# Graph attention on one core: the last row tile's transfers in two pieces, and four PSUM banks for the scores

## Chip, cores, metric

One core of a Trainium2 chip. The metric is device time in microseconds of one execution; the kernel before has three timed runs. Engines by their short names: PE = TensorE, DVE = VectorE, ACT = ScalarE, POOL = GpSimd, SP = SyncE, which issues all DMA transfers of this kernel.

## The reference

x has 3327 rows of 512, adj is 3327 x 3327 with zeros and ones, the weights are 512 x 512.

```python
q = x @ W_q.T + b_q;  k = x @ W_k.T + b_k;  v = x @ W_v.T + b_v
z = scale * (q @ k.T) * adj
z = jnp.where(z == 0.0, -10000.0, z)
attn = softmax(z, axis=1)
x = layernorm(x + relu(attn @ v))
```

## The kernel before

The 3327 rows are cut into 26 row tiles of 128 (TILES); the last one, tile 25, has 127 rows (LAST_ROWS). The columns of the scores are cut into 7 blocks (BLOCKS): six of 512 and one of 255. All large products are made of three products in half precision (a high and a low half of each operand), so `product` issues three matmuls for each chunk of 128 (lines 643 to 645).

A preparation (up to about 120 us) loads x chunk by chunk and transposes it on PE, makes V, and multiplies the weights into A, so that the scores are G times the transposed x, with G made of A and x for two tiles at a time (`g_columns`). Then the tiles are worked in pairs, each pair in 14 steps j (STEPS): steps 0 to 6 are the blocks of the even tile, 7 to 13 those of the odd one. Every engine runs the same list of steps in an order written out by hand, pairs 0 and 1 unrolled, pairs 2 to 11 in a loop, pair 12 (tiles 24 and 25) and two draining pairs unrolled. Later stages of a tile run in later steps, by lags: the exponentials 7 steps behind the scores, the transposition of the probabilities 8, the product with V 14, the end of the tile (normalisation, store) 21.

For one block the order is: PE `scores` (line 728) writes a score bank; DVE `fill_scores` (L520, L524) takes it out, adds r, multiplies by the adjacency block, which ACT `scale_adj` (L383 by way of `copy`, L317) has scaled in place, and marks zeros; DVE takes the minimum (L531). A tile later: ACT takes the exponentials (L390) and the high halves (L317), DVE the low halves (L543) and transposes in squares of 32 (L551); SP moves the squares that leave the diagonal with 12 DMAs for each of two groups of blocks (`move_squares`, L263), DVE copies the diagonal ones (L564); PE `times_v` multiplies with V. Tile t's adjacency rows are loaded (`load_adj`, L242) when the scores of tile t - 2 are all taken, into the buffer that these left. In SP's list this load stands behind the moves of the second group of squares. ACT's order within a step is: exponentials, high halves, `scale_adj` of the tile one ahead, then the square of the deviations (L402) where there is one.

The score banks are two of the eight PSUM banks, used in turn; PE waits before block s until DVE has taken block s - 2:

```python
score_bank, t_bank, o_bank, g_bank = bank[0:2], bank[2:4], bank[4:6], bank[6:8]
deviations = t_bank[0]
if b == 0:
    pe.wait_ge(g_low, t + 1)
wait(pe, scores_taken, s - 1)
```

`g_low` is counted up by DVE's `take_g` (L506), which writes the low half of G of a tile. For an odd tile it stands in DVE's list in step 4, behind the diagonal copies and ahead of `fill_scores` of step 5. `t_bank` (two banks) is used by the transposes of x in the preparation; later `deviations`, the output of the square that only its sum is wanted of, lies in the first of them. `c_rows` is an SBUF tile that `dot_r` reads in the preparation.

Four transfers of tile 25 have 127 rows: the first load of x (`load_chunk`), the second load of x for the residual (`load_residual`, both L206), the adjacency rows (L242) and the store of the output (`store`, L254). Each raises its semaphore by 16.

Of the kernel before, what the change touches and what calls it, by code (L numbers as in the profile page):

```python
# [27 lines left out]
P = 128  # L28


def graph_attention_kernel(nc, x, adj, w_q, b_q, w_k, b_k, w_v, b_v, out):
# [3 lines left out]
    N, D = x.shape  # L35
    KD = D // P
    TILES = -(-N // P)
    LAST_ROWS = N - (TILES - 1) * P
# [29 lines left out]
    KAPPA = 1.0 / (math.sqrt(D) * FILL * G_SCALE)  # L68
    P_SHIFT = 13 * math.log(2.0)
    EPS = 1e-5  # L70

    ctx = ExitStack()
    with ctx:
# [52 lines left out]
        WvT = probs[1][:, 0:KD * D].bitcast(f16).rearrange("p (k h n) -> p k h n", k=KD, h=2)  # L126

        bank = [ctx.enter_context(nc.psum_tensor(f"bank{i}", [P, BLK], f32)) for i in range(8)]
        score_bank, t_bank, o_bank, g_bank = bank[0:2], bank[2:4], bank[4:6], bank[6:8]
        deviations = t_bank[0]  # L130
        w_bank = score_bank + g_bank


        wk_loaded, biases_loaded, bv_loaded = (sem(n) for n in ("wk_loaded", "biases_loaded", "bv_loaded"))
# [56 lines left out]
        def softmax_blocks(p, j, lag):  # L191

            t, odd, i = tile_of(p, j, lag)
            return t, odd, SOFTMAX[i] if exists(t) and i < len(SOFTMAX) else ()

        def exists(t):

            return t is not None and (not isinstance(t, int) or t < TILES)


        @block.sync
        def _(sp):
            def load_x(t, odd, rows, free_after):
                for semaphore, count in free_after:
                    wait(sp, semaphore, count)
                sp.dma_start(x_in[odd][0:rows, :], x[bass.ds(t * P, rows), :]).then_inc(x_loaded[odd], 16)  # L206

            def rows_of(t):
                return LAST_ROWS if isinstance(t, int) and t == TILES - 1 else P

            def load_chunk(c, odd):

                load_x(c, odd, rows_of(c), [(x_transposed, c - 1), (r_dot, c - 1)])

            load_chunk(0, 0)
            sp.dma_start(bk_cols[:, :], b_k.rearrange("(k p) -> p k", p=P),
                         allow_slow_non_contiguous=True).then_inc(biases_loaded, 16)
            sp.dma_start(bq_cols[:, :], b_q.rearrange("(k p) -> p k", p=P),  # L220
                         allow_slow_non_contiguous=True).then_inc(biases_loaded, 16)
            load_chunk(1, 1)
            for m in range(KD):
                sp.dma_start(wq_in[:, m, :], w_q[m * P:(m + 1) * P, :]).then_inc(wq_loaded[m], 16)
            for m in range(KD):
                sp.dma_start(wv_in[:, m, :], w_v[m * P:(m + 1) * P, :]).then_inc(wv_loaded[m], 16)
            sp.dma_start(bv_rows[:, :], b_v.rearrange("(a n) -> a n", a=1).broadcast_to([P, D])
                         ).then_inc(bv_loaded, 16)
            load_chunk(2, 0)
            load_chunk(3, 1)  # L230
            sp.dma_start(wk_in, w_k.rearrange("(k p) n -> p k n", p=P)).then_inc(wk_loaded, 16)
            with sp.Fori(2, PAIRS - 1) as p:
                load_chunk(2 * p, 0)
                load_chunk(2 * p + 1, 1)
            load_chunk(TILES - 2, 0)
            load_chunk(TILES - 1, 1)

            def load_adj(t, odd):
                rows = rows_of(t)

                wait(sp, scores_taken, BLOCKS * (t - 1))
                sp.dma_start(adj_t[odd][0:rows, 0:N], adj[bass.ds(t * P, rows), :]).then_inc(adj_loaded[odd], 16)  # L242

            def load_residual(t, odd):

                free = [(resid_added, t - 1)]
                if isinstance(t, int) and t < 2:
                    free = [(x_transposed, TILES), (r_dot, TILES)]
                load_x(t, odd, rows_of(t), free)

            def store(t, odd):
                rows = rows_of(t)
                wait(sp, y_ready, t + 1)
                sp.dma_start(out[bass.ds(t * P, rows), :], y[odd][0:rows, :]).then_inc(stored[odd], 16)  # L254

            def move_squares(t, odd, g):

                sp.wait_ge(group_turned[g], t + 1)
                sp.wait_ge(pT_free[g], t + 1)
                for i in range(QUADS):  # L260
                    for j in range(QUADS):
                        if i != j:
                            sp.dma_start(*squares(odd, g, i, j)).then_inc(squares_moved[g], 16)  # L263

            def sp_step(p, j):
                t, odd, b = tile_of(p, j, BLOCKS)
                if exists(t) and b == 0 and (not isinstance(t, int) or t + 2 < TILES):
                    load_adj(t + 2, odd)
                t, odd, blocks = softmax_blocks(p, j, LAG_T)
                for g, (_, end) in enumerate(GROUPS):  # L270
                    if end - 1 in blocks:
                        move_squares(t, odd, g)
                t, odd, b = tile_of(p, j, LAG_N)
                if exists(t) and b == 3:
                    store(t, odd)
                    if not isinstance(t, int) or t + 2 < TILES:
                        load_residual(t + 2, odd)

            sp.wait_ge(wv_transposed, KD)
            load_adj(0, 0)  # L280
            load_residual(0, 0)
            load_residual(1, 1)
            sp.wait_ge(a_product, KD)
            sp.wait_ge(g_bias_product, 1)
            load_adj(1, 1)
            for free in pT_free:
                sp.sem_inc(free, 1)
            for p in range(2):
                for j in range(STEPS):
                    sp_step(p, j)  # L290
            with sp.Fori(2, PAIRS - 1) as p:
                for j in range(STEPS):
                    sp_step(p, j)
            for p in range(PAIRS - 1, PAIRS + 2):
                for j in range(STEPS):
                    sp_step(p, j)
            for odd in range(2):
                sp.wait_ge(stored[odd], 16 * PAIRS)


        @block.gpsimd
# [13 lines left out]
        def _(act):  # L315
# [62 lines left out]

            def scale_adj(t, odd, b):
                if b == 0:  # L380
                    act.wait_ge(adj_loaded[odd], 8 * (t - odd) + 16)
                cols = slice(b * BLK, b * BLK + width[b])
                copy(adj_t[odd][:, cols], adj_t[odd][:, cols], KAPPA).then_inc(adj_scaled, 1)  # L383

# [61 lines left out]
        def _(dve):  # L446
# [15 lines left out]

            def dot_r(c, odd):
                wait(dve, r_ready, c - 1)
                dve.wait_ge(x_loaded[odd], 8 * (c - odd) + 16)
                nc.vector.tensor_tensor_reduce(out=y[odd][:, :], in0=x_in[odd][:, :], in1=c_rows[:, :], scale=1.0,
                                               scalar=0.0, op0=ALU.mult, op1=ALU.add, accum_out=r_part[odd][:, :]
                                               ).then_inc(r_dot, 1)
# [40 lines left out]
            def fill_scores(t, odd, b):  # L509
# [6 lines left out]
                for g, (first, _) in enumerate(GROUPS):  # L516
                    if b == first:
                        wait(dve, squares_moved[g], MOVED * (t - 1))
                u = probs[odd][:, cols]
                nc.vector.scalar_tensor_tensor(out=u, in0=score_bank[(odd + b) % 2][:, 0:w],  # L520
                                               scalar=r_all[:, bass.ds(t, 1)], in1=adj_t[odd][:, cols],
                                               op0=ALU.add, op1=ALU.mult).then_inc(scores_taken, 1)
                dve.wait_ge(scores_taken, s + 1)
# [43 lines left out]
            def finish_tile(t, odd):  # L567
# [12 lines left out]
                nc.vector.scalar_tensor_tensor(out=y[odd][:, :], in0=o_bank[odd][:, :], scalar=inverse[:, :],  # L580
                                               in1=bv_rows[:, :], op0=ALU.mult, op1=ALU.add).then_inc(out_taken, 1)
                dve.wait_ge(out_taken, t + 1)
                dve.wait_ge(x_loaded[odd], 16 * PAIRS + 8 * (t - odd) + 16)
                nc.vector.scalar_tensor_tensor(out=y[odd][:, :], in0=y[odd][:, :], scalar=0.0, in1=x_in[odd][:, :],
                                               op0=ALU.max, op1=ALU.add, accum_out=row_sum[:, :]).then_inc(resid_added, 1)
                dve.wait_ge(resid_added, t + 1)
# [53 lines left out]
        def _(pe):  # L640
# [4 lines left out]
                return nc.tensor.matmul(dst, lhs[1], rhs[0], start=False, stop=(j == n - 1))  # L645

            def transpose_x(c, odd):
                pe.wait_ge(x_loaded[odd], 8 * (c - odd) + 16)
# [79 lines left out]
            def scores(t, odd, b):  # L728
                s = BLOCKS * t + b
                if b == 0:  # L730
                    pe.wait_ge(g_low, t + 1)
                wait(pe, scores_taken, s - 1)
                nodes = slice(b * BLK, b * BLK + width[b])
                for k in range(KD):
                    last = product(score_bank[(odd + b) % 2][:, 0:width[b]], (G[odd][:, k, 0, :], G[odd][:, k, 1, :]),
                                   (xT[:, k, 0, nodes], xT[:, k, 1, nodes]), KD, k)
                last.then_inc(scores_ready, 1)

# [69 lines left out]
```

## Time and profile before

| | us |
|---|---|
| timed runs | 1167.49, 1167.68, 1170.61 (median 1167.68) |
| profiled execution, its span | 1170.0 (no other time of this execution is listed) |
| PE busy | 1062.7 (91%) |
| DVE busy | 868.0 (74%) |
| ACT busy | 442.0 (38%) |

The span runs from the first to the last instruction of the profiled execution. A slice of the page is a fortieth of it, 29.25 us. PEclk is the clock that TensorE was granted in tenths of full speed. In a timeline a number in brackets is the idle time of the engine ahead of the instruction, with what ended it; in the list of waits, the figures are the total, the number of waits and the longest.

### The profile page before, as it was taken

The numbers are of one execution on the slowest core, as the hardware profiler recorded it, in microseconds if no ns is written. First come the engines' busy times: TensorE is split into PE (matmuls) and PEld (weight loads), VectorE is DVE, ScalarE is ACT, GpSimd is POOL, SyncE is SP. The second block draws the span as 40 slices with busy tenths as digits, with TensorE's granted clock in tenths as the row PEclk, the third lists the DMA queues.
The fourth block names the chain that finished last, engine by engine and source line by source line (L and its number), as shares of the span: only waits on it lengthen the run. The fifth ranks groups of instructions, "written<-read, shape, count | busy, mean of one in ns | idle before, by whom it ended". The sixth has DMA issues, their size and how long they took to land.

```text
span 1170.0 us, 16533 instructions
## 1 busy us (share of the span) xinstructions
PE 1062.7 (91%) x5348; PEld 623.1 (53%) x5348; DVE 868.0 (74%) x1522; ACT 442.0 (38%) x1026; POOL 15.5 (1%) x34
## 2 busy tenths in 40 slices
PE   7999979999999999999999999999999999306983
PEld 4555445655656556565565555655656556203551
DVE  4662788879789697896978969789788897008960
ACT  3441544533345243542445424454254542005330
POOL 0000000000000000000000000000000000000000
PEclk9999989999999999999999999999999999757996
DMA  5323231324233242333413334133332332002230
GB/s 173 88 81 109 93 106 35 118 81 122 62 112 115 81 123 58 112 103 97 123 52 116 99 103 121 51 112 100 110 91 77 103 107 62 26 27 66 56 82 12
DMA packets 97687, 104.25 MB, mean 89 GB/s; under 512 B 12804, under 2 KB 82692, under 8 KB 94337
## 3 DMA queue, kind: packets, MB, share of 16 engines
q1 hardware_dynamic: 97664, 103.96, 29.7%
q8 instruction: 13, 0.21, 0.1%
q14 instruction: 10, 0.08, 0.0%
HBM read 61.32 MB, written 6.81 MB: 58 GB/s over the span
## 4 chain that ended last, share of the span: by engine, by line
issue 98%; POOL 0%; POOLq 0%; DVE 0%
POOL rstd L311 0%; POOLq L309 0%; POOLq L311 0%; DVE y L592 0%; POOL identity L303 0%; POOL identity L307 0%; POOLq L307 0%; POOL eps L305 0%; POOL minus_half L304 0%; POOLq L795 0%
## 5 line engine op out<-in xcount | busy, mean ns | idle before, releaser
L643 PE MATMUL bank<-xT,G 128*128 128x512 f16 (+1 forms) x728 | 266.7, 366 | 75.1 <-DVE probs L520 69.1
L644 PE MATMUL bank<-xT,G 128*128 128x512 f16 (+1 forms) x728 | 266.6, 366 | 0.0
L645 PE MATMUL bank<-xT,G 128*128 128x512 f16 (+1 forms) x728 | 266.6, 366 | 0.0
L643 PE MATMUL bank<-V,pT 128*128 128x512 f16 x676 | 258.3, 382 | 7.5 <-DMA pT<-probs 7.5
L644 PE MATMUL bank<-V,pT 128*128 128x512 f16 x676 | 258.0, 382 | 0.0
L645 PE MATMUL bank<-V,pT 128*128 128x512 f16 x676 | 257.8, 381 | 0.0
L390 ACT ACTIVATE probs<-probs,exp_bias 128x512 f32<-128x512 f32 (+1 forms) x182 | 123.5, 679 | 336.4 <-DVE total L570 318.7
L520 DVE SCALAR_TENSOR_TENSOR probs<-bank,r_all,adj_t 128x512 f32<-128x512 f32 (+1 forms) x182 | 128.8, 708 | 75.1 <-PE bank L645 72.2
L543 DVE TENSOR_TENSOR pairs<-probs,pairs 128x512 f16<-128x512 f32 x156 | 105.5, 729 | 92.5 <-ACT pairs L317 92.4
L317 ACT ACTIVATE adj_t<-adj_t 128x512 f32<-128x512 f32 (+1 forms) x182 | 100.2, 582 | 171.6 <-DMA adj_t<-in_adj_dram 171.6
L551 DVE STREAM_TRANSPOSE probs<-pairs 128x512 uint32<-128x512 uint32 x156 | 161.0, 1112 | 0.0
L643 PEld LDWEIGHTS bank<-xT,G 128*128 128x128 f16 x728 | 71.5, 98 | 151.3 <-DVE probs L520 74.2
L643 PEld LDWEIGHTS bank<-V,pT 128*128 128x128 f16 x676 | 97.7, 145 | 62.3 <-DMA pT<-probs 8.4
L645 PEld LDWEIGHTS bank<-V,pT 128*128 128x128 f16 x676 | 97.4, 144 | 50.3 <-issue 2.2
L524 DVE SCALAR_TENSOR_TENSOR probs<-probs 128x512 f32<-128x512 f32 (+1 forms) x182 | 119.0, 654 | 6.2
L531 DVE TENSOR_REDUCE mins<-probs 128x1 f32<-128x512 f32 (+1 forms) x182 | 115.2, 633 | 10.3 <-DVE probs L551 6.5
L644 PEld LDWEIGHTS bank<-V,pT 128*128 128x128 f16 x676 | 97.4, 144 | 47.2 <-issue 1.8
L317 ACT ACTIVATE pairs<-probs 128x512 f16<-128x512 f32 x156 | 109.7, 764 | 7.5 <-DVE probs L551 7.3
L644 PEld LDWEIGHTS bank<-xT,G 128*128 128x128 f16 x728 | 71.6, 98 | 76.4 <-issue 1.6
L645 PEld LDWEIGHTS bank<-xT,G 128*128 128x128 f16 x728 | 71.6, 98 | 76.0 <-issue 1.9
L564 DVE COPY pT<-probs 32x512 f32<-32x512 f32 (+1 forms) x208 | 86.3, 415 | 2.3 <-DVE probs L551 0.2
L643 PE MATMUL bank<-xT,A 128*128 (+1 forms) x208 | 56.7, 273 | 0.0
(70 smaller groups left out, 778.6 us busy)
## 6 DMA issues: line engine op xcount, KB each, us to landing
adj_t<-in_adj_dram SPq DMA_DIRECT2D x25, 1663.5 KB, 6.8
pT<-probs SPq DMA_DIRECT2D x312, 64.0 KB, 2.0
pT<-probs SPq DMA_DIRECT2D x312, 48.0 KB, 1.9
x_in<-in_x_dram SPq DMA_DIRECT2D x50, 256.0 KB, 2.6
out_dram<-y SPq DMA_DIRECT2D x25, 256.0 KB, 2.1
adj_t<-in_adj_dram SPq DMA_DIRECT2D x1, 1650.5 KB
probs<-in_L_gnn_W_q_dram SPq DMA_DIRECT2D x4, 256.0 KB, 4.1
adj_t<-in_L_gnn_W_v_dram SPq DMA_DIRECT2D x4, 256.0 KB, 5.1
```

Of the source, the lines that this page charges most:

```text
L317: return nc.scalar.activation(dst, src, ACT.Copy, scale=scale)
L390: nc.scalar.activation(probs[odd][:, cols], probs[odd][:, cols], ACT.Exp, bias=exp_bias[odd][:, :], scale=-FILL, accum_out=sums[odd][:, b: ...
L520: nc.vector.scalar_tensor_tensor(out=u, in0=score_bank[(odd + b) % 2][:, 0:w], scalar=r_all[:, bass.ds(t, 1)], in1=adj_t[odd][:, cols], op ...
L524: nc.vector.scalar_tensor_tensor(out=u, in0=u, scalar=0.0, in1=u, op0=ALU.is_equal, op1=ALU.subtract).then_inc(filled, 1)
L531: nc.vector.tensor_reduce(mins[:, b:b + 1], probs[odd][:, cols], axis=AX.X, op=ALU.min).then_inc(block_min, 1)
L543: nc.vector.tensor_tensor(own[:, 0:width[b], 1], probs[odd][:, b * BLK:b * BLK + width[b]], own[:, 0:width[b], 0], ALU.subtract).then_inc( ...
L551: nc.vector.transpose(turned.rearrange("p (q n c) -> p c q n", q=QUADS, n=Q), words.rearrange("p (c q n) -> p c q n", q=QUADS, n=Q)).then_ ...
L564: last = nc.vector.tensor_copy(dst, src)
L643: nc.tensor.matmul(dst, lhs[0], rhs[0], start=(j == 0), stop=False)
L644: nc.tensor.matmul(dst, lhs[0], rhs[1], start=False, stop=False)
L645: return nc.tensor.matmul(dst, lhs[1], rhs[0], start=False, stop=(j == n - 1))
```

## The change

The transfers of tile 25 are made in two pieces, of 112 rows and of 15, each with its own increment; the counts that are waited for follow from `landed` and `ALL_X`. The scores use banks 0 to 3, in an order of 14 steps in which no two of three successive blocks share a bank, and PE waits until block s - 3 is taken. `deviations` moves to the SBUF tile `c_rows`. The two places that used `score_bank` for weights name banks 0 and 1.

```diff
     EPS = 1e-5
+    EVEN_ROWS = LAST_ROWS // 16 * 16
...
-        score_bank, t_bank, o_bank, g_bank = bank[0:2], bank[2:4], bank[4:6], bank[6:8]
-        deviations = t_bank[0]
-        w_bank = score_bank + g_bank
+        score_bank, t_bank, o_bank, g_bank = bank[0:4], bank[2:4], bank[4:6], bank[6:8]
+        SCORE_BANK = [0, 1, 2, 3, 0, 1, 2, 3, 0, 1, 2, 3, 1, 2]
+        RUN_AHEAD = 3
+        deviations = c_rows
+        w_bank = bank[0:2] + g_bank
...
+        def pieces(t):
+            if isinstance(t, int) and t == TILES - 1 and EVEN_ROWS < LAST_ROWS:
+                return [(0, EVEN_ROWS), (EVEN_ROWS, LAST_ROWS - EVEN_ROWS)]
+            return [(0, P)]
+        def landed(t, odd):
+            return 8 * (t - odd) + 16 * len(pieces(t))
+        ALL_X = [16 * sum(len(pieces(c)) for c in range(odd, TILES, 2)) for odd in range(2)]
...
-                sp.dma_start(x_in[odd][0:rows, :], x[bass.ds(t * P, rows), :]).then_inc(x_loaded[odd], 16)
+                for first, rows in pieces(t):
+                    sp.dma_start(x_in[odd][first:first + rows, :], x[bass.ds(t * P + first, rows), :]
+                                 ).then_inc(x_loaded[odd], 16)
...
-                sp.dma_start(adj_t[odd][0:rows, 0:N], adj[bass.ds(t * P, rows), :]).then_inc(adj_loaded[odd], 16)
+                for first, rows in pieces(t):
+                    sp.dma_start(adj_t[odd][first:first + rows, 0:N], adj[bass.ds(t * P + first, rows), :]
+                                 ).then_inc(adj_loaded[odd], 16)
...
-                sp.dma_start(out[bass.ds(t * P, rows), :], y[odd][0:rows, :]).then_inc(stored[odd], 16)
+                for first, rows in pieces(t):
+                    sp.dma_start(out[bass.ds(t * P + first, rows), :], y[odd][first:first + rows, :]
+                                 ).then_inc(stored[odd], 16)
...
-                    act.wait_ge(adj_loaded[odd], 8 * (t - odd) + 16)
+                    act.wait_ge(adj_loaded[odd], landed(t, odd))
...
-                nc.vector.scalar_tensor_tensor(out=u, in0=score_bank[(odd + b) % 2][:, 0:w],
+                nc.vector.scalar_tensor_tensor(out=u, in0=score_bank[SCORE_BANK[BLOCKS * odd + b]][:, 0:w],
...
-                wait(pe, scores_taken, s - 1)
+                wait(pe, scores_taken, s + 1 - RUN_AHEAD)
...
-                    last = product(score_bank[(odd + b) % 2][:, 0:width[b]], (G[odd][:, k, 0, :], G[odd][:, k, 1, :]),
+                    last = product(score_bank[SCORE_BANK[BLOCKS * odd + b]][:, 0:width[b]], (G[odd][:, k, 0, :], G[odd][:, k, 1, :]),
```

## Rows read from the trace of the kernel before

**Rows 1.** Page, part 2: busy tenths of PE, its clock, in 40 slices.

```profile
PE   7999979999999999999999999999999999306983
...
PEclk9999989999999999999999999999999999757996
```

**Rows 2.** Waits of the whole span: who waited for whom, total us, times, longest.

```profile
ACT adj_t L317 <- DMA adj_t<-in_adj_dram: 171.6, 24, 64.3
...
PE bank L643 <- DVE probs L520: 69.1, 13, 55.9
```

**Rows 3.** Timeline, tile 25's adjacency load: start, duration, engine, operation [idle before].

```profile
988.16 0.28 SPq L242 DMA_DIRECT2D adj_t<-in_adj_dram  x1
...
1053.65 0.63 ACT L317 ACTIVATE adj_t<-adj_t 128x512 f32<-128x512 f32 x1 [64.29 <-DMA adj_t<-in_adj_dram]
...
1056.38 1.35 DVE L543 TENSOR_TENSOR pairs<-probs,pairs 128x512 f16<-128x512 f32 x2 [61.10 <-ACT pairs L317]
...
1061.63 0.61 PE L643 MATMUL bank<-xT,G 128*128 128x512 f16 x1 [55.92 <-DVE probs L520]
```

**Rows 4.** Page, part 6: DMA issues, count, KB each, us to landing.

```profile
adj_t<-in_adj_dram SPq DMA_DIRECT2D x25, 1663.5 KB, 6.8
...
out_dram<-y SPq DMA_DIRECT2D x25, 256.0 KB, 2.1
```

**Rows 5.** That load: us; busy of PE, PEld, DVE, ACT, POOL; PEclk, DMA, GB/s.

```profile
1010.00:1020.00 10.00, 0.00 (x0) 0.00 (x0) 0.00 (x0) 0.00 (x0) 0.00 (x0) 0.50 0.06 27
```

**Rows 6.** Timeline of one pair inside the loop.

```profile
314.01 7.67 SPq L263 DMA_DIRECT2D pT<-probs  x12
322.81 0.33 SPq L242 DMA_DIRECT2D adj_t<-in_adj_dram  x1
...
332.36 1.38 DVE L543 TENSOR_TENSOR pairs<-probs,pairs 128x512 f16<-128x512 f32 x2 [2.67 <-ACT pairs L317]
...
347.46 0.69 DVE L506 TENSOR_TENSOR G<-g_full,G 128x512 f16<-128x512 f32 x1
348.07 0.74 DVE L520 SCALAR_TENSOR_TENSOR probs<-bank,r_all,adj_t 128x512 f32<-128x512 f32 x1
...
348.88 0.39 PE L643 MATMUL bank<-xT,G 128*128 128x512 f16 x1 [1.26 <-DVE probs L520]
```

**Rows 7.** Two stretches of the tail, columns as in rows 5.

```profile
1074.00:1100.00 26.00, 26.00 (x122) 14.48 (x121) 25.23 (x46) 10.67 (x24) 0.92 (x1) 1.00 0.17 42
...
1144.00:1153.00 9.00, 8.73 (x29) 4.13 (x27) 0.17 (x1) 0.00 (x0) 0.00 (x0) 0.73 0.00 0
```

**Rows 8.** Waits of the DMA queue of SP: the store at the end.

```profile
SPq L298 <- DMA out_dram<-y: 12.4, 1, 12.4
```

**Rows 9.** Timeline of the tail: the residual's load, the squares behind it, PE.

```profile
1126.84 0.30 SPq L206 DMA_DIRECT2D x_in<-in_x_dram  x1
1127.23 4.78 SPq L263 DMA_DIRECT2D pT<-probs  x1
...
1127.66 0.44 PE L643 MATMUL bank<-V,pT 128*128 128x512 f16 x1 [4.14 <-DMA pT<-probs]
...
1143.30 0.65 PE L643 MATMUL bank<-V,pT 128*128 128x512 f16 x1 [3.37 <-DMA pT<-probs]
```

**Rows 10.** Timeline of the end: the last square, the last store.

```profile
1154.54 0.69 ACT L402 ACTIVATE bank<-y,minus_mean 128x512 f32<-128x512 f32 x1 [23.62 <-DVE minus_mean L587]
...
1156.92 0.27 SPq L254 DMA_DIRECT2D out_dram<-y  x1
```

**Rows 11.** Timeline of PE: the wait before the loop, first and last of ten.

```profile
165.51 0.61 PE L643 MATMUL bank<-xT,G 128*128 128x512 f16 x1 [6.02 <-DVE G L506]
...
274.83 0.39 PE L643 MATMUL bank<-xT,G 128*128 128x512 f16 x1 [0.99 <-DVE probs L520]
...
940.71 0.39 PE L643 MATMUL bank<-xT,G 128*128 128x512 f16 x1 [0.94 <-DVE probs L520]
```

**Rows 12.** Page, part 5: exponentials; busy us, mean ns | idle before.

```profile
L390 ACT ACTIVATE probs<-probs,exp_bias 128x512 f32<-128x512 f32 (+1 forms) x182 | 123.5, 679 | 336.4 <-DVE total L570 318.7
```

More of the change, by code:

```diff
@@ L128, in graph_attention_kernel @@
         bank = [ctx.enter_context(nc.psum_tensor(f"bank{i}", [P, BLK], f32)) for i in range(8)]
-        score_bank, t_bank, o_bank, g_bank = bank[0:2], bank[2:4], bank[4:6], bank[6:8]
-        deviations = t_bank[0]
-        w_bank = score_bank + g_bank
+        score_bank, t_bank, o_bank, g_bank = bank[0:4], bank[2:4], bank[4:6], bank[6:8]
+        SCORE_BANK = [0, 1, 2, 3, 0, 1, 2, 3, 0, 1, 2, 3, 1, 2]
+        RUN_AHEAD = 3
+        assert len(SCORE_BANK) == STEPS
+        assert all(SCORE_BANK[j] != SCORE_BANK[(j + d) % STEPS] for j in range(STEPS) for d in range(1, RUN_AHEAD))
+        deviations = c_rows
+        w_bank = bank[0:2] + g_bank
         wk_loaded, biases_loaded, bv_loaded = (sem(n) for n in ("wk_loaded", "biases_loaded", "bv_loaded"))
@@ L202, in _, with load_x @@
         def _(sp):
-            def load_x(t, odd, rows, free_after):
+            def load_x(t, odd, free_after):
                 for semaphore, count in free_after:
                     wait(sp, semaphore, count)
-                sp.dma_start(x_in[odd][0:rows, :], x[bass.ds(t * P, rows), :]).then_inc(x_loaded[odd], 16)
-            def rows_of(t):
-                return LAST_ROWS if isinstance(t, int) and t == TILES - 1 else P
+                for first, rows in pieces(t):
+                    sp.dma_start(x_in[odd][first:first + rows, :], x[bass.ds(t * P + first, rows), :]
+                                 ).then_inc(x_loaded[odd], 16)
             def load_chunk(c, odd):
-                load_x(c, odd, rows_of(c), [(x_transposed, c - 1), (r_dot, c - 1)])
+                load_x(c, odd, [(x_transposed, c - 1), (r_dot, c - 1)])
             load_chunk(0, 0)
@@ L238, in load_adj @@
             def load_adj(t, odd):
-                rows = rows_of(t)
                 wait(sp, scores_taken, BLOCKS * (t - 1))
-                sp.dma_start(adj_t[odd][0:rows, 0:N], adj[bass.ds(t * P, rows), :]).then_inc(adj_loaded[odd], 16)
+                for first, rows in pieces(t):
+                    sp.dma_start(adj_t[odd][first:first + rows, 0:N], adj[bass.ds(t * P + first, rows), :]
+                                 ).then_inc(adj_loaded[odd], 16)
             def load_residual(t, odd):
@@ L248, in load_residual @@
                     free = [(x_transposed, TILES), (r_dot, TILES)]
-                load_x(t, odd, rows_of(t), free)
+                load_x(t, odd, free)
             def store(t, odd):
-                rows = rows_of(t)
                 wait(sp, y_ready, t + 1)
-                sp.dma_start(out[bass.ds(t * P, rows), :], y[odd][0:rows, :]).then_inc(stored[odd], 16)
+                for first, rows in pieces(t):
+                    sp.dma_start(out[bass.ds(t * P + first, rows), :], y[odd][first:first + rows, :]
+                                 ).then_inc(stored[odd], 16)
             def move_squares(t, odd, g):
@@ L297, in _ @@
             for odd in range(2):
-                sp.wait_ge(stored[odd], 16 * PAIRS)
+                sp.wait_ge(stored[odd], ALL_X[odd])
         @block.gpsimd
@@ L464, in dot_r @@
                 wait(dve, r_ready, c - 1)
-                dve.wait_ge(x_loaded[odd], 8 * (c - odd) + 16)
+                dve.wait_ge(x_loaded[odd], landed(c, odd))
                 nc.vector.tensor_tensor_reduce(out=y[odd][:, :], in0=x_in[odd][:, :], in1=c_rows[:, :], scale=1.0,
@@ L582, in finish_tile @@
                 dve.wait_ge(out_taken, t + 1)
-                dve.wait_ge(x_loaded[odd], 16 * PAIRS + 8 * (t - odd) + 16)
+                dve.wait_ge(x_loaded[odd], ALL_X[odd] + landed(t, odd))
                 nc.vector.scalar_tensor_tensor(out=y[odd][:, :], in0=y[odd][:, :], scalar=0.0, in1=x_in[odd][:, :],
@@ L647, in transpose_x @@
             def transpose_x(c, odd):
-                pe.wait_ge(x_loaded[odd], 8 * (c - odd) + 16)
+                pe.wait_ge(x_loaded[odd], landed(c, odd))
                 wait(pe, xT_low, c - 1)
```

## The prediction, made before the changed kernel had run

> **What bounds the kernel now.** I read the page first: busy shares and the forty slices. TensorE (PE) is busy at 9 tenths or more in every slice of the loop and has its hole in two of the last six slices; its clock digits, too, are 8 or 9 until there and fall only in the last six [rows 1]. So the main loop is bound by TensorE, and what can be won in quantity is in the holes. The second view is the table of waits [rows 2]. Two entries matter: ScalarE waited 171.6 us for adjacency rows, once for 64.3 us; and PE waited 69.1 us in 13 waits for VectorE's L520 to release a score bank, once for 55.9 us. The third view is the timeline, read backwards from the longest PE wait [rows 3]. SyncE issues the adjacency rows of tile 25, the last one, at 988.16. ScalarE gets them at 1053.65, VectorE can go on at 1056.38, PE at 1061.63. The 25 full loads land in 6.8 us (median) [rows 4], this one in 65. While it runs, the DMA engines are busy at 0.06, which is one sixteenth, and move 27 GB/s [rows 5]: one engine of sixteen carries all 127 rows.
>
> From this point every number is made against the profiled execution, whose span is 1170.0 us. The three timed runs have a median of 1167.68 and reach 1170.61, so the profiled one is 2.3 us above their median; I subtract the same saving from both.
>
> **Part 1, the adjacency load of tile 25.** With 112 rows in one transfer and 15 in another, 112 is seven rows for each of sixteen engines. For the 15 rows no row of this trace shows how they are dealt out. One end: 15 engines take a row each, the load per engine is again eight rows, and the whole lands like a full tile. Other end: one engine takes all 15. By the 127 rows in 65.5 us (0.52 us a row) that is 7.7 us behind the seven rows (3.6 us) that this engine has already, so about 6 us later than a full tile. I take the first end, because a full tile's 128 rows are so much nearer to it, and keep the other for the range.
>
> The Trainium skill, "DMA: Bandwidth & Descriptors", section "Why a DMA increments its semaphore by 16 and not by 1", says that a transfer is dealt to the largest number of engines up to 16 that divides its slowest dimension; by it 127 rows give one engine, which the share of 0.06 agrees with [rows 5], and 15 rows would give 15. By the same page's "Rules for kernel authors", on the other hand, two transfers to disjoint partitions gain nothing over one, as they share the same engines; that would leave this load at 65 us and is the fourth rival.
>
> What the repaired load gives is read from a pair inside the loop. There SyncE issues the adjacency rows at 322.81 and VectorE starts L543, the first operation that had waited for them (by way of ScalarE), at 332.36: 9.55 us later [rows 6]. Placed at 988.16, with 0.4 us for the second issue, that is 998.1. It was 1056.38 [rows 3]. **Gain 58.3 us**, between 52 (15 rows on one engine) and 58.7 (second issue free). This is longer than PE's 55.9, because PE was not late at once. I count at VectorE because it is saturated from there on: busy 25.23 of 26 us in the stretch from 1074 to 1100 [rows 7]. So the tail behind 1056.38 moves forward as a block.
>
> **Part 2, the other transfers of tile 25.** There are three more with 127 rows.
> (a) The first load of x, in the preparation: TensorE does not touch this chunk before the weights are multiplied, so I cost it at nothing; without that cover it would cost the 12 us that one engine needs for 254 KB (the store's wait [rows 8]).
> (b) The load of x for the residual. SyncE issues it at 1126.84, and the next move of squares, at 1127.23, holds SyncE for 4.78 us, where in the loop twelve of them take 7.67, which is 0.64 each [rows 6]; PE then waits 3.37 us for these squares, until 1143.30 [rows 9]. They queue behind the slow load on its engine. With it split, the twelve moves are issued from about 1127.7 (one more issue of 0.5) at 0.64 us, the last at 1134.8, and land some 2 us later (the stores' 2.1 [rows 4]). PE is free for them at 1143.30 - 3.37 = 1139.93, so the wait goes. And with it a consequence: behind that wait the granted clock was 0.73 in the mean from 1144 to 1153, and the products took 8.73 us there and 0.7 ahead, 9.4 for the last 30; at the pitch of the stretch with clock 1.00, 26.00 us for 122, which is 0.213 us each, they take 6.4 [rows 7]. So the gain is 3.4 for the wait and 3.0 for the clock: **6.3 us**. Ends: 3.4, if the low clock of the wait before it (PE's 4.14 us until 1127.66 [rows 9], which stays) reaches into these 30, and 8, if that dip goes too.
> (c) The last store. Issued at 1156.92 [rows 10], it is waited for during 12.4 us [rows 8], and the span ends 13.1 us after the issue. With a split: two issues of 0.6 us and a landing of 2.1 us, the median of stores of 128 rows [rows 4], and 0.4 to the end of the program: 3.4 us. **Gain 9.7 us**; 8.4 if one engine takes the 15 rows (1.5 us more).
> The price of part 2 is one more issue per transfer on SyncE's queue, four in all. (a) and (b) are ahead of work with slack; those of the adjacency load and of the store are in the sums above.
>
> **Part 3, four score banks.** TensorE may now run three blocks ahead of VectorE in place of two. It waits for a bank in ten pairs of the loop, once per pair, before the first block of the odd tile: 0.99 us at the first, 0.94 at the last, 1.26 at the one shown [rows 6, 11], 11.8 in all. With three blocks of room that wait has no object: the bank asked for was emptied a block earlier. But the same block also needs G of the odd tile, and VectorE writes its low half (L506) immediately ahead of the L520 that PE waited for: 347.46 to 348.15, then L520 from 348.07, then PE at 348.88 [rows 6]. So PE starts at about 348.21 and the wait for G takes over. The gain is 0.67 us a pair, not 1.26. VectorE's chain from 332.36 has no hole up to this point, so L506 does not come earlier by itself. The period is TensorE's: what SyncE, ScalarE and VectorE do up to L506 starts from the last product of the tile before, so 0.67 us less in each pair is 0.67 us less in the sum. **Gain 6.7 us** for ten pairs; ends 0 and 11.8.
> Ahead of the second pair PE waits 6.02 us for L506 [rows 11] in any case, with VectorE saturated; nothing is won. In the tail VectorE is the bound, so the eleventh such wait gives nothing either.
> The square of the deviations now goes to SBUF. It took 0.69 us into PSUM [rows 10], the exponentials take 0.679 (mean, one short block in seven) into SBUF [rows 12]; one of them lies on the path at the end, so I put it at nothing, ends -0.1 and +0.1.
> The Trainium skill, "ScalarE: Activation LUTs", section "Step-by-step: what each stage is for", calls PSUM the quicker destination for ScalarE and so speaks against this edit; at these two durations the difference would be under 0.1 us on the path, and the sum is the same by either.
>
> **Sum.** 58.3 + 6.3 + 9.7 + 6.7 = 81.0. The profiled execution would have a span of 1089.0, the median would be 1167.7 - 81.0 = **1086.7 us**.
>
> **Rivals.**
> 1. One engine takes the 15 rows: 6 us later adjacency, 1.3 at the store: 1094. For it: one engine took 127. Against: nothing in the trace but that a full tile is spread. 0.07.
> 2. The banks give nothing, since PE meets another wait at once: 1093.4. For it: G's wait sits right in front. Against: L506 ends 0.67 us ahead of L520 in each pair. 0.06.
> 3. The whole bank wait goes: 5.1 less, 1081.6. It needs an earlier L506, and VectorE has no hole ahead of it. 0.04.
> 4. The split doesn't do what it says: the slow rate belongs to these rows or to the end of the tensors, not to the number 127, so each piece is carried by one engine. Then only the banks gain, less 0.6 for the store's second issue: about 1161.6. Against: the middle of the tensors shows no case of another count. 0.03.
> 5. Slower than before: TensorE falls to the lower clock level inside the loop, at the wait for G in the ten pairs. The price is one more pitch, 0.213 us [rows 7], for each product there. Above 380 products, 38 in each pair, it takes more than the 81 us gained; a quarter of a pair (85 products) would give 1086.7 + 181 = 1268. For it: behind the waits of 4.14 and 3.37 us the clock was low. Against: the ten waits that are there now, longer than what would be left, show no lower digit [rows 1]. 0.01.
>
> **How the numbers follow.** The forecast has 0.78, with 0.01 for what I have not thought of. Its own ends: 1080 (clock dip in the tail gone, 1.9; whole waits, 5.1) and 1097 (no gain from the banks, 6.7; low clock stays in the last 30 products, 2.9, with the 15 rows a little late). Rivals 1 to 3 lie inside. The range 1080 to 1097 leaves out rivals 4, 5 and the rest. Runs of this kernel lie within 0.3% of each other, so a change of over 3.5 us can be told from none: faster 0.97, within 0.3% 0.01, slower 0.02.
>
> **What the profile after would show.** Adjacency of tile 25 landed by about 7 us after its issue, and no PE hole of tens of us; if it lands after 13, rival 1. In each pair one PE wait of 0.3 to 0.8 us whose releaser is L506, not L520; if it is named L520, the banks do not work as I say. A tail with one PE wait for squares in place of two. The span ending 3 to 4 us behind the last store's issue. The sum is wrong if VectorE is not saturated behind the repaired load, or if the clock in the tail falls elsewhere.

## The result, and the profile after

The changed kernel takes 1095.7 us (median; 1094.31 to 1096.19) beside 1167.59 us before: ratio 0.9374, interval 0.9358 to 0.9389. That is 73 us by the ratio and 71.9 by the medians, where 81.0 were forecast. In a second measurement, made with the last experiments, the ratio was 0.9359 (0.9329 to 0.9388). The profiled execution has a span of 1092.5 us, 77.5 less than the profiled one before.

The page of the changed kernel, parts 1 and 2 (busy time; busy tenths and clock in 40 slices, now 27.3 us each):

```profile
PE 1058.3 (97%) x5348; PEld 624.1 (57%) x5348; DVE 869.0 (80%) x1522; ACT 441.9 (40%) x1026; POOL 15.5 (1%) x34
...
PE   7999989999999999999999999999999999999986
...
PEclk9998998999999999999999999999999999999998
```

The hole in the last slices of [rows 1] is gone, and with it the low clock digits there. What remains is a dip to 0.50, the lower of the clock's two levels (1.2 GHz), in and behind the one wait of the tail that is left, from 1064 to 1070. The list of waits of the changed kernel (total, number, longest), to be read beside [rows 2]:

```profile
ACT adj_t L334 <- DMA adj_t<-in_adj_dram: 114.5, 24, 8.3
...
PE bank L660 <- DVE G L523: 15.5, 12, 7.0
...
PE bank L660 <- DMA pT<-probs: 4.9, 1, 4.9
```

No wait of PE for a score bank is left; PE waits for G in its place, in twelve waits. Lines are numbered anew: L660 to L662 are the three products, L523 the low half of G (L506 before), L537 the operation that empties a score bank (L520 before), L560 the low halves of the probabilities (L543 before), L334 the copy that scales the adjacency (L317), L257 its load (L242), L270 the store (L254). The wait of SP for the last store, 12.4 us in [rows 8]:

```profile
SPq L315 <- DMA out_dram<-y: 1.5, 1, 1.5
```

And the timeline of the changed kernel at the places of [rows 11], [rows 3] and the tail:

```profile
166.58 0.61 PE L660 MATMUL bank<-xT,G 128*128 128x512 f16 x1 [6.96 <-DVE G L523]
275.03 0.39 PE L660 MATMUL bank<-xT,G 128*128 128x512 f16 x1 [0.54 <-DVE G L523]
...
935.23 0.39 PE L660 MATMUL bank<-xT,G 128*128 128x512 f16 x1 [0.66 <-DVE G L523]
...
982.37 0.89 SPq L257 DMA_DIRECT2D adj_t<-in_adj_dram  x2
...
992.21 0.63 ACT L334 ACTIVATE adj_t<-adj_t 128x512 f32<-128x512 f32 x1 [8.32 <-DMA adj_t<-in_adj_dram]
...
994.96 1.36 DVE L560 TENSOR_TENSOR pairs<-probs,pairs 128x512 f16<-128x512 f32 x2 [5.15 <-ACT pairs L334]
...
1010.83 0.39 PE L660 MATMUL bank<-xT,G 128*128 128x512 f16 x1 [2.81 <-DVE G L523]
...
1066.44 0.65 PE L660 MATMUL bank<-V,pT 128*128 128x512 f16 x1 [4.92 <-DMA pT<-probs]
...
1085.63 0.75 DVE L597 SCALAR_TENSOR_TENSOR y<-bank,inverse,bv_rows 128x512 f32<-128x512 f32 x1 [14.28 <-PE bank L662]
...
1089.72 0.81 SPq L270 DMA_DIRECT2D out_dram<-y  x2
```

From these lines the 77.5 us can be split along the path. Up to the issue of tile 25's adjacency (982.37, before 988.16): 5.8. From the issue to L560 (12.59, before 1056.38 - 988.16 = 68.22): 55.6. From there to the operation behind the last product, L597 (90.67; before, the same operation started at 1152.83, so 96.45): 5.8. From the last store's issue to the end (2.8, before 13.1): 10.3. Forecast were 6.7, 58.3, 6.3 and 9.7. The first of the four stretches also holds the preparation, in which the changed kernel's execution lost 1.1 (PE starts on the second pair at 166.58, before at 165.51); from there to the issue it gained 6.9.

### The profile page after: what moved, and what is told of

Same layout as the page of the kernel before. It is cut to its first block, busy times and chain, and to the rows that moved or that the text cites. A ratio compares the mean times of both kernels' runs of the same rounds, so it can differ in the third digit from the quotient of the medians.

```text
span 1092.5 us, 16537 instructions
## 1 busy us (share of the span) xinstructions
PE 1058.3 (97%) x5348; PEld 624.1 (57%) x5348; DVE 869.0 (80%) x1522; ACT 441.9 (40%) x1026; POOL 15.5 (1%) x34
## 4 chain that ended last, share of the span: by engine, by line
issue 99%; POOL 0%; POOLq 0%; DVE 0%
POOL rstd L328 0%; POOLq L326 0%; POOLq L328 0%; DVE y L609 0%; POOL identity L320 0%; POOL identity L324 0%; POOLq L324 0%; POOL eps L322 0%; POOL minus_half L321 0%; POOLq L812 0%
## 5 line engine op out<-in xcount | busy, mean ns | idle before, releaser
L660 PE MATMUL bank<-xT,G 128*128 128x512 f16 (+1 forms) x728 | 265.7, 365 | 15.5 <-DVE G L523 15.5
L662 PE MATMUL bank<-xT,G 128*128 128x512 f16 (+1 forms) x728 | 265.4, 364 | 0.0
L660 PE MATMUL bank<-V,pT 128*128 128x512 f16 x676 | 257.1, 380 | 4.9 <-DMA pT<-probs 4.9
L662 PE MATMUL bank<-V,pT 128*128 128x512 f16 x676 | 257.0, 380 | 0.0
L537 DVE SCALAR_TENSOR_TENSOR probs<-bank,r_all,adj_t 128x512 f32<-128x512 f32 (+1 forms) x182 | 128.8, 708 | 67.9 <-PE bank L662 65.0
L334 ACT ACTIVATE adj_t<-adj_t 128x512 f32<-128x512 f32 (+1 forms) x182 | 100.2, 583 | 114.5 <-DMA adj_t<-in_adj_dram 114.5
L560 DVE TENSOR_TENSOR pairs<-probs,pairs 128x512 f16<-128x512 f32 x156 | 105.8, 732 | 36.4 <-ACT pairs L334 36.1
L660 PEld LDWEIGHTS bank<-V,pT 128*128 128x128 f16 x676 | 97.6, 144 | 58.4 <-DMA pT<-probs 5.4
L662 PEld LDWEIGHTS bank<-V,pT 128*128 128x128 f16 x676 | 97.3, 144 | 49.3 <-issue 1.0
L548 DVE TENSOR_REDUCE mins<-probs 128x1 f32<-128x512 f32 (+1 forms) x182 | 115.3, 634 | 10.4 <-DVE probs L568 6.5
L660 PEld LDWEIGHTS bank<-xT,G 128*128 128x128 f16 x728 | 71.3, 98 | 90.1 <-DVE G L523 11.0
L662 PEld LDWEIGHTS bank<-xT,G 128*128 128x128 f16 x728 | 71.3, 98 | 75.3 <-issue 0.8
L334 ACT ACTIVATE pairs<-probs 128x512 f16<-128x512 f32 x156 | 109.8, 764 | 8.3 <-DVE probs L568 8.3
L662 PE MATMUL bank<-xT,A 128*128 (+1 forms) x208 | 56.7, 273 | 0.0
```

The source lines that it names most:

```text
L334: return nc.scalar.activation(dst, src, ACT.Copy, scale=scale)
L537: nc.vector.scalar_tensor_tensor(out=u, in0=score_bank[SCORE_BANK[BLOCKS * odd + b]][:, 0:w], scalar=r_all[:, bass.ds(t, 1)], in1=adj_t[od ...
L548: nc.vector.tensor_reduce(mins[:, b:b + 1], probs[odd][:, cols], axis=AX.X, op=ALU.min).then_inc(block_min, 1)
L560: nc.vector.tensor_tensor(own[:, 0:width[b], 1], probs[odd][:, b * BLK:b * BLK + width[b]], own[:, 0:width[b], 0], ALU.subtract).then_inc( ...
L660: nc.tensor.matmul(dst, lhs[0], rhs[0], start=(j == 0), stop=False)
```

## The experiments

All times below are medians; ratios are against runs of the kernel before on the same chip, whose median was 1168.2 to 1169.4 us there. Diffs are against the changed kernel.

### One part at a time

The transfers alone (two banks, deviations in PSUM):

```diff
-        SCORE_BANK = [0, 1, 2, 3, 0, 1, 2, 3, 0, 1, 2, 3, 1, 2]
-        RUN_AHEAD = 3
-        deviations = c_rows
+        SCORE_BANK = [j % 2 for j in range(STEPS)]
+        RUN_AHEAD = 2
+        deviations = t_bank[0]
```

> The transfers of tile 25 in two pieces, but two score banks and the deviations in PSUM as before. Theory: in the loop four banks save about 0.65 us in each of ten pairs, because the wait for G takes over from the wait for the bank; so this kernel loses 6.5 us against the changed one, 1095.7 + 6.5 = 1102 us, and shows ten PE waits of 1.0 to 1.4 us released by the score bank's VectorE operation. Rival 1, the banks give nothing: 1096. Rival 2, the banks took the whole wait of 11.8 us: 1107.

Measured: 1101.06 us, ratio 0.9426 (0.9414 to 0.9439). Its waits and one of the ten in the loop:

```profile
PE bank L660 <- DVE probs L537: 15.1, 12, 3.3
```

```profile
345.65 0.39 PE L660 MATMUL bank<-xT,G 128*128 128x512 f16 x1 [1.18 <-DVE probs L537]
```

The waits for the bank are back, 11.1 us in ten pairs. Against the changed kernel that is 0.0052 to 0.0067 in the ratio (its two measurements), 6 to 8 us. Neither rival fits.

The banks alone (127 rows in one transfer):

```diff
-                return [(0, EVEN_ROWS), (EVEN_ROWS, LAST_ROWS - EVEN_ROWS)]
+                return [(0, LAST_ROWS)]
```

> Four score banks and the deviations in SBUF, but every transfer of 127 rows whole. Theory: 6.5 us faster than before, 1161 us; ten PE waits of 0.4 to 0.9 us released by the low half of G, the adjacency of tile 25 still landing 65 us after its issue. Rival, banks give nothing: 1167.6. Rival, the whole wait goes: 1156.

Measured: 1165.17 us, ratio 0.9962 (0.9950 to 0.9975), so 4.4 us (2.9 to 5.8): less than the 6.5 expected, which lie outside the interval, and no rival fits. Its waits:

```profile
PE bank L660 <- DVE probs L537: 50.5, 1, 50.5
...
PE bank L660 <- DVE G L523: 18.6, 12, 7.0
```

The long wait of the adjacency stays, only a block later. G has taken over in the loop: ten waits of 0.20 to 0.85 us, 5.3 in all. From PE's start on the second pair to the issue of tile 25's adjacency this kernel takes 816.8 us and the changed one 815.8, the kernel before 822.7 and the transfers alone 821.1: in this stretch the banks give 4.4 to 6.9 us, by whichever pair is taken. PE's start on the second pair itself differs by some 4 us between these four executions (162.86 to 166.72), and the times contain that.

The adjacency load alone in two pieces (`pieces` asked for by kind; x and store whole; two banks):

```diff
-                for first, rows in pieces(t):
+                for first, rows in pieces(t, True):
...
-                return [(0, EVEN_ROWS), (EVEN_ROWS, LAST_ROWS - EVEN_ROWS)]
+                return [(0, EVEN_ROWS), (EVEN_ROWS, LAST_ROWS - EVEN_ROWS)] if split else [(0, LAST_ROWS)]
```

> Only the adjacency load of tile 25 in two pieces; x and the store of 127 rows whole, two score banks. Theory: the adjacency is worth 55.9 us by the trace of the changed kernel, so 1167.6 - 55.9 = 1112 us; the tail keeps its second PE wait (3 to 4 us) behind the residual's load, and the program waits some 12.4 us for the last store. Against the kernel with all transfers split it lacks 16 us. Rival: the second PE wait in the tail is not due to the residual's load but to the squares' own moves; then it shows here and in the kernel with all transfers split alike, and the distance between the two is 10 us.

Measured: 1113.22 us, ratio 0.9530 (0.9516 to 0.9544): the adjacency is worth 55.0 us (53 to 57). The distance to the transfers alone is 0.0104 of 1169, 12 us, nearer to the rival's 10 than to the 16 expected; but the rival's mechanism isn't there. The waits for squares in this kernel, and the second of them:

```profile
PE bank L660 <- DMA pT<-probs: 5.6, 2, 4.2
```

```profile
1086.74 0.44 PE L660 MATMUL bank<-V,pT 128*128 128x512 f16 x1 [1.47 <-DMA pT<-probs]
```

With the residual's load split as well, the second wait is not there (the transfers alone have one wait for squares, of 4.17 us), so it is due to that load. But here it is 1.47 us, not 3.37, and the clock stays at 1.00 (2.4 GHz) behind it, where it was 0.73 in the mean before [rows 7]. A stretch of this kernel, then one of the banks alone, where this wait was 2.86 us until 1138.68; columns as in [rows 5]:

```profile
1086.00:1089.00 3.00, 2.26 (x11) 1.54 (x12) 0.00 (x0) 0.00 (x0) 0.00 (x0) 1.00 0.01 2
```

```profile
1138.00:1142.00 4.00, 3.32 (x9) 1.44 (x10) 0.00 (x0) 0.00 (x0) 0.00 (x0) 0.57 0.00 1
```

So the clock fell behind the waits of 3.37 and 2.86 us and not behind that of 1.47. The wait is 1.9 us shorter here than before for two reasons that the timelines show: PE took 13.3 us from the first wait's end to the second wait's start, in place of 12.3, as the low clock behind the first wait lasted longer; and the squares came 15.2 us behind the issue of the first of them, in place of 16.1.

From the end of the first wait for squares to the start of the last product this kernel takes 21.1 us (1071.93 to 1093.06), the transfers alone 18.0 (1070.89 to 1088.89): the residual's load is worth 3.1 us between these two executions, where it was 5.8 between the profiled ones of the kernels before and after. Over all profiled executions, this stretch took 24.7, 22.9 and 21.1 us in the three kernels with that load whole, and 18.0 to 19.4 (mean 18.9) in the ten with it in two pieces: 4.0 us by the means.

### What is left of the loop's wait

G of the odd tile one step earlier, with four banks and with two:

```diff
-    G_STEP, G_EVEN_STEP, G_ODD_STEP = BLOCKS + 4, BLOCKS + 5, 4
+    G_STEP, G_EVEN_STEP, G_ODD_STEP = BLOCKS + 4, BLOCKS + 5, 3
```

> The changed kernel with G of the odd tile written one step earlier on ScalarE and VectorE. Theory: what is left of the loop's wait is the wait for G alone (5.7 us in ten pairs), so it vanishes and the time is 1095.7 - 5.5 = 1090 us; the 2.8 us wait at tile 25 vanishes too but gives nothing, as VectorE bounds the tail. Rival: PE meets the next wait (bank or squares) at the same place, and the time stays at 1095 to 1096.

> G of the odd tile one step earlier, as before, but with two score banks. Theory: with two banks the wait is for the release of the bank, which G's place doesn't change; the time is that of the transfers alone, 1101 us, with ten waits of about 1.1 us released by VectorE's score operation. Rival: G's place alone is worth what it gave with four banks (8 us): 1093 us.

Measured: with four banks 1086.94 us, ratio 0.9296 (0.9283 to 0.9309); with two 1099.88 us, ratio 0.9421 (0.9386 to 0.9456), which is that of the transfers alone. Their waits, first with four banks, then with two:

```profile
PE bank L660 <- DMA pT<-probs: 7.3, 1, 7.3
...
PE bank L660 <- DVE G L523: 7.0, 1, 7.0
```

```profile
PE bank L660 <- DVE probs L537: 14.9, 14, 2.8
```

With four banks the loop has no wait at all any more, and tile 25's wait for G (2.8 us) is gone and comes back as a longer wait for squares (7.3 in place of 4.9), as expected of a tail that VectorE bounds. The gain is 7 to 9 us by the ratios, and 7.3 between the spans (1092.5 and 1085.2), over the 5.5 expected; the listed idle time of a wait is counted from the modelled end of the last product, 0.38 us from its start, where the next would start after 0.21, so each of the ten waits costs some 0.17 more than its figure. With two banks the same edit is worth nothing that can be told: two bounds lie behind each other here, the bank and G, and removing one of them gives only the distance between them.

### Why the split load lands late

The adjacency of four whole tiles cut in several ways (the awaited counts follow):

```diff
+        WAYS = {1: [(0, 128)], 2: [(0, 112), (112, 16)], 3: [(0, 112), (112, 15), (127, 1)], 4: [(0, 64), (64, 64)]}
+        def pieces_adj(t):
+            return WAYS[t] if isinstance(t, int) and t in WAYS else pieces(t)
```

> The changed kernel, with the adjacency loads of four whole tiles also cut: tile 2 into 112 + 16 rows, tile 3 into 112 + 15 + 1, tile 4 into 64 + 64; tile 1 whole. A whole tile lands 6.6 to 7.4 us after its issue; tile 25 as 112 + 15 landed 9.4 us after the second issue, 9.8 after the first. Theory A, two transfers in one queue cost this whatever their sizes: all three cut tiles land 9 to 10 us after the first issue. Theory B, it is the 15 rows, which cannot be dealt to sixteen engines: tile 3 lands late (9 to 10), tiles 2 and 4 within 7 to 8.

Measured (a single run, 1096.57 us): timeline of tiles 2, 3 and 4, the issue on SP (L269 here) and the first use on ScalarE (L346), which was waiting:

```profile
138.99 0.80 SPq L269 DMA_DIRECT2D adj_t<-in_adj_dram  x2
...
149.42 0.63 ACT L346 ACTIVATE adj_t<-adj_t 128x512 f32<-128x512 f32 x1 [6.32 <-DMA adj_t<-in_adj_dram]
...
171.99 1.67 SPq L269 DMA_DIRECT2D adj_t<-in_adj_dram  x3
...
182.54 0.63 ACT L346 ACTIVATE adj_t<-adj_t 128x512 f32<-128x512 f32 x1 [8.51 <-DMA adj_t<-in_adj_dram]
...
212.66 1.24 SPq L269 DMA_DIRECT2D adj_t<-in_adj_dram  x2
...
223.00 0.63 ACT L346 ACTIVATE adj_t<-adj_t 128x512 f32<-128x512 f32 x1 [8.56 <-DMA adj_t<-in_adj_dram]
```

10.4, 10.6 and 10.3 us, whatever the sizes, where a whole tile is in use 6.6 to 7.5 us behind its issue. So it is not the 15 rows: two halves of 64 rows, which divide by sixteen, are as late (theory A). Stretches in the middle of tile 2's load, cut here, and whole in the changed kernel; the last two columns are the share of the sixteen DMA engines and GB/s:

```profile
142.00:143.00 1.00, 1.00 (x6) 0.49 (x5) 0.61 (x2) 1.00 (x2) 0.00 (x0) 1.00 1.06 253
143.00:144.00 1.00, 1.00 (x7) 0.43 (x5) 0.96 (x2) 0.10 (x1) 0.00 (x0) 1.00 0.97 253
```

```profile
142.00:143.00 1.00, 1.00 (x7) 0.41 (x5) 0.61 (x2) 0.98 (x2) 0.00 (x0) 1.00 0.98 399
143.00:144.00 1.00, 1.00 (x6) 0.47 (x5) 0.97 (x2) 0.00 (x0) 0.00 (x0) 1.00 1.00 426
```

The engines are as busy by this share (it passes 1 here, so packets in flight together must each be counted), and move 253 GB/s in place of 399 to 426. Why two transfers in flight are slower than one isn't shown by these runs.

The Trainium skill, "DMA: Bandwidth & Descriptors", section "Rules for kernel authors", advises one transfer in place of two to disjoint partitions, since both share the same engines; for whole tiles this run agrees, and shows a loss of 2.9 to 3.8 us against the same tiles in the changed kernel.

The 15 rows issued ahead of the 112, in all four places:

```diff
-                return [(0, EVEN_ROWS), (EVEN_ROWS, LAST_ROWS - EVEN_ROWS)]
+                return [(EVEN_ROWS, LAST_ROWS - EVEN_ROWS), (0, EVEN_ROWS)]
```

> The changed kernel with the 15 rows issued ahead of the 112 in all four places. If the small piece is late because it queues behind the large one (theory A), nothing is won or at most the 0.5 us of its issue: 1095 to 1096 us, the adjacency landing 9 to 10 us after the first issue. If the large piece runs undisturbed once the small one is out of the way, it lands within 8 us and the time is 1094.

Measured: 1090.98 us, ratio 0.9336 (0.9303 to 0.9370). Issues of tile 25's adjacency with their us to landing, and the first use:

```profile
adj_t<-in_adj_dram SPq DMA_DIRECT2D x1, 1455.6 KB, 7.9
adj_t<-in_adj_dram SPq DMA_DIRECT2D x1, 194.9 KB, 3.6
```

```profile
988.89 0.63 ACT L334 ACTIVATE adj_t<-adj_t 128x512 f32<-128x512 f32 x1 [6.89 <-DMA adj_t<-in_adj_dram]
```

The first issue was at 980.49, so the rows are used 8.4 us behind it, 1.4 less than the 9.8 of the changed kernel. The 112 rows landed in 7.9 us, within the 8 of the second theory. The whole gain, 3 to 5 us by the medians, is larger than that, and the interval reaches into the changed kernel's. Of the 2.9 us between the profiled spans 1.9 lie ahead of that issue, in the preparation and the loop, where the edit touches one load of x; they need not be the order's. The 15 rows landed in 3.6 us; on one engine, at 0.52 us a row, they would have needed 7.8. So they are spread, which is the end that the prediction took. How widely shows at the last store of this kernel, where the 15 rows move first and nothing else does; columns as in [rows 5]:

```profile
1087.30:1087.40 0.10, 0.00 (x0) 0.00 (x0) 0.00 (x0) 0.00 (x0) 0.00 (x0) 0.50 0.64 143
```

One engine moved 27 GB/s [rows 5], so at 143 GB/s six or more were at work; the share of 0.64 would be ten, if no packets overlap. The rule of the Trainium skill that the prediction cites, "DMA: Bandwidth & Descriptors", section "Why a DMA increments its semaphore by 16 and not by 1", agrees with this.

### A version that is faster than both

The adjacency load ahead of the twelve moves of the second group of squares on SP's queue:

```diff
-                t, odd, blocks = softmax_blocks(p, j, LAG_T)
                 for g, (_, end) in enumerate(GROUPS):
+                    t, odd, blocks = softmax_blocks(p, j, LAG_T + 3 * g)
                     if end - 1 in blocks:
                         move_squares(t, odd, g)
```

> The changed kernel with each tile's adjacency load issued ahead of the twelve moves of the second group of squares in place of behind them, so some 8 us earlier. Theory: the chain that makes G late in the loop, and VectorE late at tile 25 (a hole of 5.15 us), starts at this load; ScalarE no longer waits for it, the loop's waits go (5.5 us) and the tail starts up to 5 us earlier: 1085 us. Rival: the moves, now queued behind 1.66 MB, land too late and PE waits for squares instead: 1096 us or more.

Measured: 1083.19 us, ratio 0.9265 (0.9229 to 0.9301). Its waits, and ScalarE's at tile 25:

```profile
PE bank L660 <- DVE G L523: 7.0, 1, 7.0
...
ACT adj_t L334 <- DMA adj_t<-in_adj_dram: 6.1, 3, 3.3
...
PE bank L660 <- DMA pT<-probs: 4.1, 1, 4.1
```

```profile
966.82 1.64 SPq L257 DMA_DIRECT2D adj_t<-in_adj_dram  x2
```

```profile
977.31 0.63 ACT L334 ACTIVATE adj_t<-adj_t 128x512 f32<-128x512 f32 x1 [0.19 <-DMA adj_t<-in_adj_dram]
```

ScalarE's waits for adjacency fall from 114.5 to 6.1 us, PE has no wait in the loop, and VectorE none of 5.15 us at tile 25. The load of tile 25 lands no sooner behind its issue than before (10.5 us, where it was 9.8); it only starts in time. (In SP's list it is the moves that were put three steps later, so that the load stands ahead of them.)

Two variants of it, the 15 rows first, and two banks:

> The adjacency load ahead of the second group's moves, and the 15 rows issued ahead of the 112 in all four places. Theory: with the load early ScalarE waits only 0.19 us for tile 25, so the order of the pieces no longer matters there; what is left is under 1 us at the store: 1082 to 1083 us. Rival: the order of the pieces is worth its 4 us by another way than the adjacency (the residual, the store, the preparation): 1079.

> The adjacency load ahead of the second group's moves, but with two score banks and the deviations in PSUM. Theory: with the chain started 3 to 5 us earlier VectorE releases the bank before PE asks for it, so two banks do as well as four: 1083 to 1084 us, no PE wait in the loop. Rival: PE still waits for the bank at each odd tile, as the block just before is always taken late: 6 to 12 us more, 1089 to 1095.

Measured: 1083.61 us, ratio 0.9262 (0.9235 to 0.9289), and 1084.58 us, ratio 0.9271 (0.9243 to 0.9300). Neither can be told from the version itself, so neither rival fits: the order of the pieces gives nothing here. The waits with two banks:

```profile
PE bank L660 <- DVE G L523: 6.0, 1, 6.0
...
PE bank L660 <- DMA pT<-probs: 4.2, 1, 4.2
...
PE bank L660 <- DVE probs L537: 0.7, 1, 0.7
```

The one wait for a bank that remains lies before the loop. Four banks covered a lateness whose cause was the place of a load in SP's list; with the load in time, two are enough.

The changed kernel was measured once more beside these two:

> The changed kernel once more, beside the two others on one chip. 1095 to 1096 us if the first measurement stands; the adjacency of tile 25 landing 9 to 10 us after its first issue, one PE wait of 4 to 5 us in the tail.

Measured: 1094.28 us, ratio 0.9359 (0.9329 to 0.9388); ScalarE's longest wait for adjacency 8.0 us, G's ten waits 0.17 to 0.73 us, one wait for squares of 4.1 us.

## Why the prediction came out as it did

The direction and the places were right, and the measured time lies in the range. The gain was forecast 8 to 9 us too high. Of the 9.1 us between 81.0 and the 71.9 of the medians, 3.5 lie between the sum and the profiled spans (77.5), most of them in the adjacency load, and 5.6 in the step from spans to medians.

**The adjacency load (58.3; 55.0 by its own experiment, 55.6 in the trace).** One engine for 127 rows, and the 15 rows spread (over six engines or more at the store): that held. The step that failed is "the whole lands like a full tile", with 0.4 us for the second issue. It was in use 9.8 us behind the issue, not 7.2: two transfers in flight take 10.3 to 10.6 us for a whole tile too. The bound, 6 us later, was right to be kept, but for a cause I had not named. That VectorE is saturated from there and the tail moves forward as a block held: from the first operation behind the load to PE's wait for squares it took 71.5 us, before 71.3.

**The residual's load and the clock (6.3; 3.1 between two executions, 5.8 between the profiled ones, 4.0 by the means of all).** The second wait for squares went, as forecast, and with the load whole it came back. That the clock is low behind it held in both executions in which it was some 3 us long. The mis-sized term is the wait, and with it the clock, taken from one execution: in another the wait was 1.47 us and the clock 1.00 behind it. That the profiled pair comes near to 6.3 is partly luck, as the kernel before happened to show the longest of the three waits. The first load of x, put at nothing, shows nothing: PE starts on the second pair at 163.64 with it whole (the adjacency alone), and at 162.86 with it split (the transfers alone).

**The last store (9.7; 10.3).** Short by 0.6 us. The four terms given for the time behind the issue add up to 3.7 and not to the 3.4 that was used; it took 2.8, as the two issues took 0.81 together and not 1.2. With the residual's load it is 12 us by the experiments, where the two were forecast as 16.0.

**Four banks (6.7; 6 to 8 between the transfers alone and all, 4.4 for the banks alone, 6.9 in the loop of the profiled pair).** The reading that G stands behind the bank held line by line: the releaser changed from the score operation to G, the ten waits summed to 11.8 before and 5.7 after, and G one step earlier removed the wait that was left, but with four banks only. What I did not see is the origin: both are late because the adjacency load stands behind twelve moves in SP's list; with the load ahead of them both waits are gone from the loop, with two banks as with four.

**The square of the deviations.** Put at nothing. Into SBUF the last one took 0.72 us in the changed kernel, where it took 0.69 into PSUM [rows 10]; over all 26 the medians are 0.711 and 0.672, inside the 0.1 allowed. The line of ScalarE's timeline:

```profile
1087.34 0.72 ACT L419 ACTIVATE c_rows<-y,minus_mean 128x512 f32<-128x512 f32 x1 [17.65 <-DVE minus_mean L604]
```

**From the profile to the median.** I subtracted the saving from the median, with the profiled execution taken as 2.3 us slower. But a time is not a span: the changed kernel's profiled execution took 1094.31 us with a span of 1092.5, and one of the kernel before 1169.29 with 1167.5, 1.8 more each. So the span of 1170.0 stands for some 1171.8 us, 4.2 over the median, and the changed kernel's profile was 1.4 under its own: 5.6 us between 77.5 and 71.9. This step failed, and where the 5.6 us lie isn't shown. One place in which executions differ is the preparation, by TensorE's clock. The changed kernel, then the transfers alone, columns as in [rows 5]:

```profile
94.00:98.00 4.00, 4.00 (x6) 1.50 (x5) 0.00 (x0) 0.00 (x0) 0.00 (x0) 0.52 0.00 0
```

```profile
94.00:98.00 4.00, 4.00 (x10) 1.71 (x9) 0.69 (x1) 0.60 (x1) 0.00 (x0) 1.00 0.00 0
```

PE starts on the second pair at 166.58 in the one and at 162.86 in the other. The kernel before shows such a dip as well (0.57 in the same stretch), so it doesn't account for the 5.6 us. Which execution meets it isn't explained here.

**The rivals.** The 15 rows on one engine: no (3.6 us to land). No gain from the banks: no. The whole bank wait gone: no, but either of two small edits reaches it, G one step earlier or the load ahead of the moves. The split without effect, by the Trainium skill's advice against two transfers ("DMA: Bandwidth & Descriptors", section "Rules for kernel authors"): no for 127 rows, where it changes the number of engines. The lower clock in the loop: no, it was 1.00 from 240 to 980 us.

## What to carry to other kernels

A single transfer that lands ten times later than its siblings is worth a look at its row count before anything else; cutting it so that its pieces spread gave here nearly all of the time back, but not the time of one whole transfer. When the wait to be removed ends within a microsecond of another event on the releasing engine, the next wait is that event: price the edit at the distance, and follow both back to what makes them late, which here was the place of one load in SP's list. Take a saving that hangs on one short wait, and on the clock behind it, from more than one execution, or give it its whole width in the range. And don't set a span against a time, or one execution against a median: here this step cost more than any wrong term.

## What the runs showed of the hardware that was not expected

A load of 1.66 MB cut in two, at 112 + 16 or 64 + 64 rows, was in use 10.3 to 10.4 us behind its first issue in place of 6.6 to 7.5, with the DMA engines as busy and moving 253 GB/s in place of 399 to 426 in the middle. The 64 rows issued first landed in 6.4 us, hardly sooner than a whole tile (median 6.7 in that run). Each way was run once. One transfer confined to one engine also held up the queue of its issuer: the next issue took 4.78 us in place of 0.64, though it was another transfer's [rows 6, 9]; it was 4.25 and 3.82 us in the two other runs in which the residual's load was whole, and 0.64 again with it split.
